# A recommender tower on one core: low parts of the tables in halves, set-up work and last-tile blocks placed elsewhere

### What does this kernel compute?

```python
e = jnp.stack([tbl_0[ids[:, 0]], ..., tbl_25[ids[:, 25]]], axis=1)
all_emb = jnp.concatenate([r_bottom_output[:, None, :], e], axis=1)
gram = jnp.einsum('bfd,bgd->bfg', all_emb, all_emb)
z = gram[:, _TRIU_I, _TRIU_J]                      # 351 pairs, k=1
h = jnp.concatenate([z.reshape(z.shape[0], -1), r_bottom_output], axis=1)
h = jnp.maximum(h @ W_top1 + b_top1, 0.0)          # 479 -> 512
h = jnp.maximum(h @ W_top2 + b_top2, 0.0)          # 512 -> 256
y = h @ W_top3                                     # 256 -> 1
```

### Which lines change?

- Each table's low part is made in two instructions of half the columns, with a pick between them; before, only the first two tables had this. TensorE waits for the half that it needs, and a table's raw buffer is given back after the second half.
- The selectors (used to spread the ids) are made for the first three tables ahead of the ids, for the rest behind them. Half of `pairs` is cleared at the start, half after the one-hot stage; the padding of tile 0 goes to ScalarE at the start, that of tiles 2 and 3 behind the products of tile 1.
- The last quad is turned into two PSUM banks, and VectorE and ScalarE copy two slots each.
- `c1` goes from before `a21` to behind `q33`, `a22` from before `g3` to behind it (EARLY 3 to 2), and ScalarE takes the relu of the two late blocks after 10 instead of 6 of its pieces. Three dummy matmuls ("fill") stand between `b2` and `zh`. `c0` goes ahead of `q31`.

```diff
@@ -43,7 +43,8 @@
 SPLITS = 3
 AHEAD = 2
 WARM = (4, 3, 3)
-EARLY = 3
+EARLY = 2
+FILLS = 3
 ONEHOT_TABLES = [f for f in range(NTAB) if VOCAB[f] == TROWS][:ONEHOT]
 GATHER_TABLES = [f for f in range(NTAB) if f not in ONEHOT_TABLES]
 
@@ -117,8 +118,8 @@
 
 ORDER = """
     o0 o1 q00 o2 q01 o3 q02 o4 r0 q03 o5 q10 o6 q11 o7 o8 o9
-    q12 q13 g0 m00 l0 m01 g1 m10 q20 q21 m11 q22 a00 a01 a02 q23 a03 g2 m2 b0 q30 a10 a11 a12 a13 q31 c0 b1 q32
-    a20 c1 a21 q33 a22 g3 m3 a23 zt b2 zh z1 z2 c2
+    q12 q13 g0 m00 l0 m01 g1 m10 q20 q21 m11 q22 a00 a01 a02 q23 a03 g2 m2 b0 q30 a10 a11 a12 a13 c0 q31 b1 q32
+    a20 a21 q33 c1 g3 m3 a22 a23 zt b2 f3 zh z1 z2 c2
 """
 
 
@@ -148,6 +149,7 @@
               (2, 0): 4, (2, 1): 5, (2, 2): 6, (2, 3): 4, (3, 0): 5, (3, 1): 4, (3, 2): 5, (3, 3): 4}
 IDB_BANK, LATE_BANK, H1_BANK, H1_TAIL_BANK, H2_BANK = 2, 3, 7, 5, 6
 FIRST_PRODUCTS, PRODUCTS_BANK = 4, 0
+LAST_QUAD, SPLIT_QUAD, SECOND_BANK = (LAST, QUADS - 1), 2, 5
 BANK = [QUAD_BANKS.get((t, i), TURN_BANKS[n % len(TURN_BANKS)]) if step == "quad" else TURN_BANKS[n % len(TURN_BANKS)]
         for n, (step, t, i) in enumerate(TURNS)]
 BEFORE = [max((m for m in range(n) if BANK[m] == BANK[n]), default=None) for n in range(len(TURNS))]
@@ -168,7 +170,7 @@
 
 BY_ENGINE = [share_pieces(t) for t in range(TILES)]
 DVE, SCALAR = 0, 1
-RELU_AFTER = 6
+RELU_AFTER = 10
 HEAD = 8
 CUTS = {0: (20, 14), 1: (10, 10)}
 
@@ -344,6 +348,14 @@
 
             return 2 * k + 1 + c // (CHUNKS // 4) if k in HALVED else k + 1 + len(HALVED)
 
+        def half_chunks(buf, step):
+
+            return buf.rearrange("p (h c) d -> p h c d", h=2)[:, :, step * CHUNKS // 4:(step + 1) * CHUNKS // 4, :]
+
+        def low_steps(k, c):
+
+            return 2 * k + 1 + c // (CHUNKS // 4)
+
         @block.sync
         def _(sp):
             sp.dma_start(idx[:], ids.rearrange("(p t) f -> p t f", t=TILES)).then_inc(s_idx, 16)
@@ -351,7 +363,7 @@
             load_first_table(sp, 1)
             for k in range(1, ONEHOT):
                 if k >= RAWS:
-                    sp.wait_ge(s_lo, split_steps(k - RAWS, CHUNKS // 2 - 1))
+                    sp.wait_ge(s_lo, low_steps(k - RAWS, CHUNKS // 2 - 1))
                 load_table(sp, k)
                 if k == RAWS - 1:
                     sp.dma_start(bot[:], bottom.rearrange("(p t) d -> p t d", t=TILES)).then_inc(s_bottom, 16)
@@ -420,8 +432,11 @@
                     pe.wait_ge(s_pairD, moved(DVE, 1))
                     pe.wait_ge(s_pairA, moved(SCALAR, 1))
                 pe.wait_ge(s_gather[t][q], 16 * len(slots))
+                if (t, q) == LAST_QUAD:
+                    wait_emptied(pe, n - 1)
                 for k, slot in enumerate(slots):
-                    last = nc.tensor.transpose(all_ps[:, BANK[n], k, :], emb[:, t % 2, slot - FIRST_GATHERED, :], ident[:])
+                    bank = SECOND_BANK if (t, q) == LAST_QUAD and k >= SPLIT_QUAD else BANK[n]
+                    last = nc.tensor.transpose(all_ps[:, bank, k, :], emb[:, t % 2, slot - FIRST_GATHERED, :], ident[:])
                 last.then_inc(s_turn, 1)
 
             def select(acc, k, c, first, end):
@@ -439,8 +454,8 @@
                 first, end = columns(k)
                 acc = all_ps[:, BANK[n], :, :].rearrange("p t b -> p (t b)")[:, first:end]
                 for c in range(CHUNKS // 2):
-                    if c == 0 or k in HALVED:
-                        pe.wait_ge(s_lo, split_steps(k, c))
+                    if c % (CHUNKS // 4) == 0:
+                        pe.wait_ge(s_lo, low_steps(k, c))
                     pe.wait_ge(s_pick, k * CHUNKS // 2 + c + 1)
                     last = select(acc, k, c, first, end)
                     if c < CHUNKS // 2 - 1 and k < FULL - 1:
@@ -461,7 +476,12 @@
 
             def gram(t):
                 wait_turns(pe, last_turn(t) if t else turn("onehot", 0, FULL - 1))
-                pe.wait_ge(s_pad, t + 1)
+                if t:
+                    pe.wait_ge(s_pad, t)
+                else:
+                    pe.wait_ge(s_pad0, 1)
+                if t == LAST:
+                    pe.wait_ge(s_lastquad, 1)
                 if t >= LATE_TILES:
                     pe.wait_ge(s_rest, 1)
                     pe.wait_ge(s_pairD, moved(DVE, t))
@@ -536,6 +556,8 @@
             def spread_ids(k):
                 if k >= 2:
                     pe.wait_ge(s_less, k - 1)
+                if k > AHEAD:
+                    pe.wait_ge(s_sel, 2)
                 nc.tensor.matmul(idb_ps[k % 2], sel[:, k, :], idval[:], start=True, stop=True).then_inc(s_idmm, 1)
 
             pe.wait_ge(s_sel, 1)
@@ -564,6 +586,8 @@
                     layer1(t, i)
                 if step == "layer2":
                     layer2(t)
+                if step == "fill":
+                    fill(all_ps[:, H1_TAIL_BANK], FILLS)
                 if step == "layer3":
                     layer3(t)
                 if step == "last_turned_bottom":
@@ -601,6 +625,8 @@
             src = all_ps[:, BANK[n], :, :]
             if step == "quad":
                 slots = quad_slots(t, i)
+                if (t, i) == LAST_QUAD:
+                    slots = slots[:SPLIT_QUAD]
                 src = src[:, 0:len(slots), :].rearrange("p s b -> p b s")
                 dst = embT[:, t * P:(t + 1) * P, slots[0]:slots[-1] + 1]
             elif step == "onehot":
@@ -613,6 +639,12 @@
                 dst = embT[:, :, 0]
             copy(dst, src).then_inc(done, 1)
 
+        def move_last_slots(copy):
+
+            slots = quad_slots(*LAST_QUAD)
+            copy(embT[:, LAST * P:B, slots[SPLIT_QUAD]:slots[-1] + 1],
+                 all_ps[:, SECOND_BANK, SPLIT_QUAD:len(slots), :].rearrange("p s b -> p b s")).then_inc(s_lastquad, 1)
+
         def move_late(copy):
             width = ONEHOT - FULL + 1
             copy(embT[:, LATE_TILES * P:B, FULL:ONEHOT + 1],
@@ -655,19 +687,23 @@
                     nc.vector.tensor_scalar(pick[:, c], idb[:, k % IDBS], rowid[:, c:c + 1], None,
                                             ALU.is_equal).then_inc(s_pick, 1)
 
-            def low_parts(k, step=0):
-                dve.wait_ge(s_hi, split_steps(k, 0) + step)
-                nc.vector.tensor_tensor(split_chunks(lo[:, k % SPLITS], k, step), split_chunks(raw[:, k % RAWS], k, step),
-                                        split_chunks(hi[:, k % SPLITS], k, step), ALU.subtract).then_inc(s_lo, 1)
-
-            def late_one_hot():
+            def low_parts(k, step):
+                dve.wait_ge(s_hi, split_steps(k, step * CHUNKS // 4))
+                nc.vector.tensor_tensor(half_chunks(lo[:, k % SPLITS], step), half_chunks(raw[:, k % RAWS], step),
+                                        half_chunks(hi[:, k % SPLITS], step), ALU.subtract).then_inc(s_lo, 1)
+
+            def late_one_hot(begin, end):
 
                 k = FULL
                 dve.wait_ge(s_less, k + 1)
                 dve.wait_ge(s_turn, turn("onehot", 0, FULL - 1) + 1)
-                for c in range(CHUNKS // 2):
+                for c in range(begin, end):
                     nc.vector.tensor_scalar(pick[:, c, :, 0:LATE_TILES * P], idb[:, k % IDBS, :, LATE_TILES * P:B], rowid[:, c:c + 1],
                                             None, ALU.is_equal).then_inc(s_pick, 1)
+
+            def clear(first, end):
+                for c in range(first, end):
+                    nc.vector.memset(pairs[:, c, :], 0.0).then_inc(s_clear, 1)
 
             def pad(t):
                 nc.vector.memset(embT[:, t * P:(t + 1) * P, NF:SLOT], 0.0).then_inc(s_pad, 1)
@@ -675,45 +711,53 @@
             nc.vector.memset(zeros[:], 0.0).then_inc(s_zeros, 1)
             nc.vector.memset(idval[:].bitcast(F32), 0.0).then_inc(s_idzero, 1)
             dve.wait_ge(s_ident, 1)
-            nc.vector.tensor_copy(sel[:], ident[:, 0:ONEHOT].unsqueeze(2).to_broadcast([P, ONEHOT, TP])).then_inc(s_sel, 1)
+            def selectors(first, end):
+                nc.vector.tensor_copy(sel[:, first:end, :],
+                                      ident[:, first:end].unsqueeze(2).to_broadcast([P, end - first, TP])).then_inc(s_sel, 1)
+
+            selectors(0, AHEAD + 1)
             dve.wait_ge(s_idrow, 16)
             dve.wait_ge(s_idzero, 1)
             nc.vector.tensor_copy(idval[0:ONEHOT].rearrange("o (t p) -> o t p", t=TILES),
                                   idrow[:].rearrange("o (p t) -> o t p", t=TILES)).then_inc(s_idval, 1)
-            for c in range(PAIR_CHUNKS):
-                nc.vector.memset(pairs[:, c, :], 0.0).then_inc(s_clear, 1)
+            selectors(AHEAD + 1, ONEHOT)
+            clear(0, PAIR_CHUNKS // 2)
             dve.wait_ge(s_rowid, 1)
             one_hot(0, 0, 2)
-            low_parts(0)
+            low_parts(0, 0)
             one_hot(0, 2, 3)
             low_parts(0, 1)
             one_hot(0, 3, CHUNKS // 2)
             for step, t, i in STEPS:
                 if step == "onehot" and i == 0:
                     one_hot(1, 0, 2)
```

(32 more changed lines are left out.)

### What does the profiler show before the change?

The page is one execution under the profiler, slowest core; times in us unless marked ns, Lnnn a source line. Parts: engine busy times, 40 slices in busy tenths (PEclk is TensorE's granted clock), DMA queues, the critical chain, the costliest instruction groups (busy, mean ns, idle before and its releaser), DMA issues.

```text
span 107.9 us, 2635 instructions
## 1 busy us (share of the span) xinstructions
PE 98.6 (91%) x1031; PEld 83.9 (78%) x1031; DVE 78.2 (72%) x168; ACT 70.2 (65%) x171; POOL 65.1 (60%) x69
## 2 busy tenths in 40 slices
PE   5799999998979979999999979899997999993992
PEld 1338888876768858888999969799995999982991
DVE  6999999997929994999988769804983231886111
ACT  4394699888696979475248769944984204898121
POOL 3777787777778777777777777777776600000000
PEclk9999999999999999999999999999999999999999
DMA  1689999999772865355422228122111110000000
GB/s 29 197 235 235 217 241 231 252 241 237 172 220 59 230 160 146 48 147 137 137 56 70 56 46 246 49 61 70 52 49 49 49 24 6 0 12 0 0 0 1
DMA packets 6087, 12.05 MB, mean 112 GB/s; under 512 B 2040, under 2 KB 3052, under 8 KB 6074
## 3 DMA queue, kind: packets, MB, share of 16 engines
q1 hardware_dynamic: 4068, 7.79, 28.5%
q0 software_dynamic: 1984, 4.07, 15.4%
q10 hardware_dynamic: 22, 0.02, 0.1%
HBM read 11.87 MB, written 0.00 MB: 110 GB/s over the span
## 4 chain that ended last, share of the span: by engine, by line
POOL 46%; PE 26%; issue 14%; DVE 8%; DMA 4%
POOL emb L386 46%; PE all_ps L489 10%; DVE pairs L628 6%; PE all_ps L476 5%; PE all_ps L517 4%; DMA emb<-in_tbl,idx 2%; PE all_ps L485 2%; PE all_ps L424 2%; DMA idx<-in_ids 2%; PE all_ps L588 2%; PE all_ps L524 1%; DVE embT L614 1%; PE all_ps L595 0%; DVE y L744 0%; DVE y L732 0%
## 5 line engine op out<-in xcount | busy, mean ns | idle before, releaser
L386 POOL DMA_INDIRECT emb<-in_tbl,idx x62 | 64.3, 1037 | 20.2 <-issue 18.6
L431 PE MATMUL all_ps<-pick,hi 125*128 125x512 f32 (+1 forms) x96 | 34.8, 371 | 0.1
L433 PE MATMUL all_ps<-pick,lo 125*128 125x512 f32 (+1 forms) x96 | 34.0, 364 | 0.0
L655 DVE TENSOR_SCALAR pick<-idb,rowid 125x1024 fp32r<-125x1024 f32 x40 | 28.6, 760 | 4.4 <-PE all_ps L433 4.4
L628 DVE COPY pairs<-all_ps 27x128 f32<-27x128 f32 (+10 forms) x86 | 23.0, 267 | 10.7 <-PE all_ps L476 8.0
L628 ACT COPY pairs<-all_ps 27x128 f32<-27x128 f32 (+9 forms) x90 | 22.2, 247 | 9.8 <-PE all_ps L476 7.7
L614 ACT COPY embT<-all_ps 128x512 f32<-128x512 f32 (+1 forms) x20 | 17.6, 936 | 7.1 <-PE all_ps L433 6.6
L431 PEld LDWEIGHTS all_ps<-pick,hi 125*128 125x128 f32 x96 | 18.1, 188 | 4.0 <-issue 0.8
L433 PEld LDWEIGHTS all_ps<-pick,lo 125*128 125x128 f32 x96 | 18.1, 189 | 2.8
L489 PE MATMUL all_ps<-pairs,w1p 128*128 128x128 f32 x128 | 16.4, 275 | 0.0
L489 PEld LDWEIGHTS all_ps<-pairs,w1p 128*128 128x128 f32 x128 | 15.3, 192 | 0.0
(11 more groups left out here) (41 smaller groups left out, 53.1 us busy)
## 6 DMA issues: line engine op xcount, KB each, us to landing
raw<-in_tbl SPq DMA_DIRECT2D x10, 448.0 KB
w1p<-in_w_pairs SPq DMA_DIRECT2D x4, 256.0 KB
emb<-in_tbl,idx POOLq DMA_INDIRECT x62, 3.5
raw<-in_tbl SPq DMA_DIRECT2D x10, 52.0 KB
w2s<-in_w SPq DMA_DIRECT2D x1, 512.0 KB
raw<-in_tbl SPq DMA_DIRECT2D x2, 224.0 KB
bot<-in_bottom SPq DMA_DIRECT2D x1, 256.0 KB, 9.4
w1b<-in_w_bottom SPq DMA_DIRECT2D x1, 256.0 KB
```

Source lines behind the costliest of these rows:

```text
L386: pool.indirect_dma_start(emb[:, t % 2, slot - FIRST_GATHERED, :], None, tables[f], bass.IndirectOffsetOnAxis(ap=idx[:, t, f:f + 1], axis= ...
L431: nc.tensor.matmul(acc, hi[:, k % SPLITS, chunk, :], pick[:, c, half, first:end], start=(c + half == 0), stop=False)
L433: last = nc.tensor.matmul(acc, lo[:, k % SPLITS, chunk, :], pick[:, c, half, first:end], start=False, stop=(chunk == CHUNKS - 1))
L655: nc.vector.tensor_scalar(pick[:, c], idb[:, k % IDBS], rowid[:, c:c + 1], None, ALU.is_equal).then_inc(s_pick, 1)
```

### How fast was the old version?

| what | value |
|---|---|
| time, median of 3 (lowest to highest) | 110.16 us (109.06 to 111.88) |
| profiled execution: time, span of its trace | 109.74 us, 107.9 us |
| busy: TensorE, its weight loads | 98.6 us (91%), 83.9 us (78%) |
| busy: VectorE, ScalarE, GpSimd | 78.2 us (72%), 70.2 us (65%), 65.1 us (60%) |
| granted TensorE clock | full over the whole span |
| chain that ended last, by engine | GpSimd 46%, TensorE 26%, issue 14%, VectorE 8%, DMA 4% |
| third layer of tile 1 (line 524), between two first-layer blocks | 0.60 us of TensorE |
| 13 low-part subtractions (line 660) | 13.6 us of VectorE, mean 1048 ns |
| 62 gathers (line 386) | 64.3 us of GpSimd, mean 1037 ns, 0.30 us between them |

### Did it help?

New time over old: 0.9881, so faster.

The changed kernel takes 107.84 us (107.62 to 108.31) against 109.61 us of the kernel before in the same comparison: a ratio of 0.9881, 95% interval 0.983 to 0.993. (The ratio leaves out disturbed executions, which is why it is nearer to one than the quotient of the medians.) The forecast was 108.8 us. The profiled execution took 108.31 us with a span of 106.5 us, 1.4 us under the 107.9 us of before.

A forecast was written before the change was run, and what follows sets the result against it. The prediction took the gathers on GpSimd to set the floor of the last turn. Turn 0.4, gathers 0.5 and shorter step 0.5 sum to 1.4 us off 110.16 us: 108.8 us, 8 in 10 between 107.4 and 110.0.

The forecast's parts named there:

- The floor by the gathers: Before the last turn: taking work off TensorE gains at most 0.4 us unless the gathers come earlier.
- Gathers 0.5 us earlier: Gather issues on GpSimd: halved subtractions shorten holds, giving back 0 to 1.5 us, likeliest 0.5 us.
- The earlier start, the clears and the padding do not reach the path by themselves: Set-up and one-hot stage: starting that stage earlier and moving clears and padding gain nothing by themselves.
- The shorter step from the last turn to the products: Last turn to last products: shared copy and only the short third layer between, 1.65 to about 1.15 us, gaining 0.5 us.
- The shift passes to the end: After the products: pair copies and last layers are unchanged work, fills sit in a 1.80 us wait, so the gain remains.
- The other side: GpSimd: twice as many subtractions hold it twice as often, some 3 us reach the end, 113 us; over 2% slower 0.04.
- The sum of 1.4 us: Whole kernel: 0.4 (turn at the gather's floor), 0.5 (gathers) and 0.5 us (shorter step) off 110.16 us.

The follow-up runs named there:

- old end: Changed kernel with old ORDER and EARLY, relu after 6 pieces, last quad in one bank copied by VectorE alone, no fills: ratio 0.9947 to the kernel before.

### Why was the prediction right, and where its terms were off?

**Main cause.** The change is 1.2% faster (0.9881, 0.983 to 0.993) because the halved subtractions of the low parts hold GpSimd far less. GpSimd issues 62 gathers back to back, and the last one sets the earliest time of the last tile's turn. A gather issue that begins inside a VectorE instruction ends about 0.82 us after that instruction. In the kernel before, with whole subtractions of 1.21 us, four such issues took 1.46 to 1.53 us and a fifth 1.59 us instead of 0.94 us, 2.9 us of hold in sum. With the halves of 0.68 us put alone into the kernel before, the issues that begin inside one lose 0.14 us in sum. All issues together then take 61.9 instead of 64.3 us, the last gather comes 2.43 us earlier, TensorE's waits for gathers fall from 2.2 to 0.3 us, and the ratio is 0.987 (0.978 to 0.996). Whole subtractions, put back into the changed kernel, gave 1.002 (0.996 to 1.008).

**The floor by the gathers: right.** The prediction said that work taken off TensorE ahead of the last turn is worth at most 0.4 us unless the gathers come earlier. The turn moved 1.26 us, of which the last gather's issue moved 0.96 us and the slack ahead of it gave 0.30 us. With whole subtractions the last gather was 1.16 us later again, all the rest of the change was in place, and the gain was gone. The floor holds only while the gathers are late: with the halves alone the last rows land near 85.0 us, and TensorE's own work sets the turn at 86.42 us.

**Gathers 0.5 us earlier: right in kind, too small, and made of two opposite parts.** Measured was 0.96 us. The halves alone move the last gather by 2.43 us (84.91 to 82.48 us), more than the forecast's upper estimate of 1.5 us; the rest of the change gives 1.47 us back. In the changed kernel one half subtraction still holds an issue to 1.49 us, and two picks hold one each to 1.31 and 1.32 us. The reason given was sound (a subtraction that overlaps an issue lengthens it) but half the story: it is the VectorE instruction in progress, whichever it is, and picks that start after a pause hold as well. Cutting the subtractions down to 8 columns made VectorE idle between picks; fourteen issues were held by such picks, 5.5 us in sum, and the kernel took 111.84 and 111.98 us instead of 109.57 us.

**"The earlier start, the clears and the padding do not reach the path by themselves": wrong.** Making the selectors in two steps puts a cast of 0.66 us beside the first gather, whose issue then takes 1.70 instead of 1.10 us. With the selectors in one step again the last gather came 0.88 us earlier and the changed kernel to 0.9725 (0.964 to 0.981). What that part costs is not settled: 1.7 us by the ratios, 0.9 us by the medians of the two kernels, 0.4 us by the spans of their profiled executions. The forecast put the set-up at nothing and gave no reason; it looked at TensorE, and the path ran through GpSimd.

**The shorter step from the last turn to the products: right in kind, half the size.** Forecast was 0.5 us (1.65 to 1.15 us), measured 0.25 us (1.65 to 1.40 us). The term taken too small is the copy: half the slots took VectorE 0.59 us, against 0.71 us for all of them, and ScalarE 0.39 us; the products waited 0.24 us for VectorE's half.

**The shift passes to the end: right.** The products started 1.51 us earlier, the last layer 1.47 us earlier, the span is 1.4 us shorter. The fills stayed inside the wait of TensorE for the pairs, of which 0.15 us is left.

**The other side.** The prediction's case for a slower kernel, twice as many subtractions that hold GpSimd twice as often, did not come about: the 22 half subtractions held it for 0.14 us in sum with the halves alone and for 0.7 us in the changed kernel, where the 13 of before had held it for 2.9 us. (Nine more holds of 0.6 us are 5.4 us, not the 4 to 5 us that the prediction gives.)

The sum of 1.4 us was thus right partly by luck: a larger gain from the gathers was offset by the loss at the set-up and by a smaller step. Measured, its three terms are 0.30, 0.96 and 0.25 us instead of 0.4, 0.5 and 0.5 us.

### What carries over to other kernels?

Where GpSimd issues indirect gathers back to back and their last one is on the path, look at the length of every VectorE instruction that runs beside them: a hold lasts about as long as the instruction in progress has left, so two instructions of half the length cost VectorE a little (15.0 us in 22 instead of 13.6 us in 13) and hold GpSimd far less. Here an even train of short instructions was better than less work with pauses: with nearly no subtractions the kernel was 2.3 us slower. Look at the first gather too: set-up work moved beside it delays every gather behind it.

### What did the runs show of the hardware?

- Gather issues fall into step with VectorE: inside a run of picks, which start 0.66 us apart, they start every 1.32 us and lose only 0.08 us each (1.02 instead of 0.94 us). A whole subtraction of 1.21 us, or a pause, breaks the step, and the next issue pays.
- The Trainium skill (SBUF — State Buffer, Who interferes with whom) says that VectorE and GpSimd share a pair of ports under an exclusive lock, and that a `tensor_scalar`, which a pick is, can take the pair. The traces agree in kind: issues end 0.12 us behind a pick that begins inside them and 0.82 us behind one in which they begin. The same section of the Trainium skill says that a VectorE operation with two inputs in SBUF contends with a GpSimd instruction that reads SBUF, not with one that only writes it, and infers that such an operation leaves the writing of descriptors alone. The subtraction is such an operation, and in the kernel before four issues that began inside a whole one ended 0.82 us after it. For these gathers, which take their row numbers from SBUF, the inference does not hold, and the measurement decides; whether the reading of the row numbers is what is held was not tested.
- A cast of 128 x 1000 selector columns took 0.66 us, one of 128 x 375 took 0.49 us, and one of 128 x 1375 took 1.53 us: the even count ran at 1.7 to 2.0 times the rate of the odd ones. Nothing here tests the reason.
- After the 1.81 us wait for the pairs, TensorE's granted clock fell to its lower level of 1.2 GHz for part of the next stretch in the profiled executions of three kernels with the old end; the kernel before had the same wait in its own and kept 2.4 GHz. The stretch from 98.00 to 103.20 us, with halves alone and then in the kernel before (length; busy time and count of TensorE, its weight loads, VectorE, ScalarE and GpSimd; granted clock; DMA share; GB/s):

```profile
98.00:103.20 5.20, 5.20 (x34) 5.20 (x34) 0.70 (x2) 0.46 (x2) 0.00 (x0) 0.67 0.00 0
```

```profile
98.00:103.20 5.20, 4.04 (x36) 4.04 (x37) 1.71 (x6) 1.77 (x7) 0.00 (x0) 1.00 0.00 0
```

  The 32 matmuls of the last first layer took 5.36 us there and 3.74 us at full clock. No profiled execution with the fills in that wait shows it. Over the executions of one comparison the mean granted clock was below full in 1 of 14 with the fills and the rest of the new end, and in 16 of 34 with the old end. So the new end mostly keeps the clock, which neither the prediction nor the ratios above count.
